# Attention inside a gated block: the query projection reads the raw stream, with weights scaled per tile on GpSimd

### Which function is being tuned?

```python
def _layernorm(x, axis=-1, eps=1e-05):
    m = mean(x); v = var(x)
    return (x - m) / sqrt(v + eps)

def _L0_xattn_ref(Q, K, V, Wq, bq, Wk, bk, Wv, bv, gamma):   # 64 channels, 512 positions
    q = jnp.einsum('oc,bcn->bon', Wq, Q) + bq[None, :, None]
    k = jnp.einsum('oc,bcn->bon', Wk, K) + bk[None, :, None]
    v = jnp.einsum('oc,bcn->bon', Wv, V) + bv[None, :, None]
    energy = jnp.einsum('bcn,bcm->bnm', q, k)
    attention = jax.nn.softmax(energy, axis=-1)
    out = jnp.einsum('bcm,bnm->bcn', v, attention)
    return gamma * out + V

x = x + tanh(g_xattn[0]) * _L0_xattn_ref(_layernorm(x), ctx_4096, ctx_4096, Wq, bq, Wk, bk, Wv, bv, gamma)
x = x + tanh(g_ffn[0]) * _L0_ffn_ref(_layernorm(x), w_gate, w_up, w_down, ri_in, ri_mid)
```

### What does the change do?

The normalised row is `rstd * x + nmr`, with one `rstd` and one `nmr` per channel of a tile. GpSimd multiplies each row of `wq2` (one channel) by that channel's `rstd` into one of two small buffers, and the matmul takes `X` itself. The share of `nmr` is one matmul of `wq2` with all 16 columns of `nmr`, made once; VectorE adds the query bias to it and so fills `qk_bias`, one column per tile, which replaces `col[:, 4:5]` where the bank is read. ScalarE's `normalise` is gone, and `X` gives a moving operand addressed by a register in the loop. The buffers `xn` become the place of the scaled weights.

```diff
-        xn = [xg[i][:, :] for i in range(2)]
+        wq_now = [xg[0][:, i * 2 * QK:(i + 1) * 2 * QK] for i in range(2)]
+        qk_bias = ln_b
...
+        Q_BIAS = PS[0:2 * QK, 7, 256:256 + TILES]
...
             pool.wait_ge(ln_scales, 1)
+            pool.wait_ge(attn_weights_loaded, 6 * 16)
...
+            def scale_wq(ii, u):
+                since(pool, q_projected, ii * 2 + u - 1)
+                nc.gpsimd.tensor_tensor(wq_now[u], wq2, rstd[:, bass.ds(ii * 2 + u, 1)].broadcast_to([P, 2 * QK]),
+                                        ALU.mult).then_inc(wq_scaled[u], 1)
...
                     i1, u1, a1 = later(ii, n // 2, 1)
+                    i3, u3, a3 = later(ii, n // 2, 3)
+                    if n % 2 == 0 and a3 <= ahead:
+                        scale_wq(i3, u3)
...
+            scale_wq(0, 0)
+            scale_wq(0, 1)
+            scale_wq(1, 0)
             split_max(0, 0)
...
             def project_q(ii, u):
-                since(pe, xn_ready[u], ii + 1)
+                since(pe, wq_scaled[u], ii + 1)
                 since(pe, v_upper_ready, ii * 2 + u - 1)
                 since(pe, v_lower_ready, ii * 2 + u - 1)
-                nc.tensor.matmul(PR[0:2 * QK, :], wq2[:, :], xn[u], start=True, stop=True).then_inc(q_projected, 1)
+                nc.tensor.matmul(PR[0:2 * QK, :], wq_now[u], X[:, bass.ds(ii * (2 * N) + u * N, N)],
+                                 start=True, stop=True).then_inc(q_projected, 1)
...
             down_weights_back(0, 4)
+            pe.wait_ge(x_loaded, TILES * 16)
+            pe.wait_ge(ln_scales, 1)
+            nc.tensor.matmul(Q_BIAS, wq2[:, :], nmr, start=True, stop=True).then_inc(q_bias_made, 1)
             project_q(0, 0)
...
-            def normalise(ii, u):
-                since(act, q_projected, ii * 2 + u - 1)
-                t = ii * 2 + u
-                nc.scalar.activation(xn[u], X[:, bass.ds(t * N, N)], ACT.Identity, scale=rstd[:, bass.ds(t, 1)],
-                                     bias=nmr[:, bass.ds(t, 1)]).then_inc(xn_ready[u], 1)
...
-                nc.scalar.activation(qk_hl[u][:, 0:N], PR, ACT.Identity, bias=col[:, 4:5]).then_inc(qk_upper_ready, 1)
+                nc.scalar.activation(qk_hl[u][:, 0:N], PR, ACT.Identity,
+                                     bias=qk_bias[:, bass.ds(ii * 2 + u, 1)]).then_inc(qk_upper_ready, 1)
...
-                    if b == 1:
-                        if a3 <= ahead:
-                            normalise(i3, u3)
-                    elif a1 <= ahead:
+                    if b == 0 and a1 <= ahead:
                         residual_start(i1, u1)
                     exp(ii, n, 1)
...
-            act.wait_ge(ln_scales, 1)
-            act.wait_ge(x_loaded, TILES * 16)
-            normalise(0, 0)
-            normalise(0, 1)
+            act.wait_ge(qk_bias_ready, 2)
             down_weights_upper(0, 4)
             qk_upper(0, 0)
-            normalise(1, 0)
             down_weights_upper(4, IT)
...
             layernorm_scales(1)
+            nc.vector.tensor_copy(qk_bias[2 * QK:P, :], col[2 * QK:P, 4:5].broadcast_to([P - 2 * QK, TILES])).then_inc(qk_bias_ready, 1)
+            dve.wait_ge(q_bias_made, 1)
+            ts(qk_bias[0:2 * QK, :], Q_BIAS, col[0:2 * QK, 4:5], None, ALU.add).then_inc(qk_bias_ready, 1)
+            dve.wait_ge(qk_bias_ready, 2)
...
-                stt(qk_hl[u][:, N:2 * N], PR, col[:, 4:5], qk_hl[u][:, 0:N], ALU.add,
+                stt(qk_hl[u][:, N:2 * N], PR, qk_bias[:, bass.ds(ii * 2 + u, 1)], qk_hl[u][:, 0:N], ALU.add,
                     ALU.subtract).then_inc(qk_lower_ready, 1)
```

More of the change, by code:

```diff
@@ L276, in flamingo_block @@
         ctx_loaded = [sem(f"ctx_loaded{i}") for i in range(2)]
-        xn_ready = [sem(f"xn_ready{i}") for i in range(2)]
+        wq_scaled = [sem(f"wq_scaled{i}") for i in range(2)]
+        q_bias_made = sem("q_bias_made")
+        qk_bias_ready = sem("qk_bias_ready")
         q_projected = sem("q_projected")
@@ L1171, in attention_pass @@
                     i1, u1, a1 = later(ii, u, 1)
-                    i3, u3, a3 = later(ii, u, 3)
                     i1b, n1 = (ii, n + 1) if n < 3 else (ii + 1, 0)
```

### Where does the old version spend its time?

How to read it: one execution, slowest core, us unless ns; L and a number is a source line. 1 busy time by engine, 2 the same in 40 slices (tenths; PEclk the granted TensorE clock), 3 DMA queues, 4 the chain that set the end, 5 groups by cost and what they waited for, 6 DMA issues and landing times.

```text
span 767.6 us, 13385 instructions
## 1 busy us (share of the span) xinstructions
PE 614.5 (80%) x4490; PEld 355.2 (46%) x4490; DVE 615.8 (80%) x1103; ACT 369.4 (48%) x483; POOL 324.6 (42%) x334
## 2 busy tenths in 40 slices
PE   0540176899898988755999999999999449999997
PEld 0530154455554645543555555555555225555553
DVE  0799878689999999877587888788875688888882
ACT  0483177899999999753212221222131123434331
POOL 6567511455656565551321121112100146677761
PEclk9895589999999999995999999999999869999999
DMA  5873651132222222273300000000000001111112
GB/s 151 331 264 157 223 175 34 39 79 69 86 60 87 58 86 61 65 214 116 111 1 0 0 0 0 0 0 0 1 28 1 0 0 56 56 56 55 56 69 70
DMA packets 35768, 55.99 MB, mean 73 GB/s; under 512 B 6304, under 2 KB 20640, under 8 KB 35216
## 3 DMA queue, kind: packets, MB, share of 16 engines
q1 hardware_dynamic: 31648, 37.19, 15.5%
q0 software_dynamic: 4080, 18.29, 7.0%
HBM read 30.94 MB, written 18.22 MB: 64 GB/s over the span
## 4 chain that ended last, share of the span: by engine, by line
PE 37%; DVE 30%; issue 14%; ACT 8%; POOL 4%; DMA 4%; SPq 1%; DVEq 1%; POOLq 0%; ACTq 0%
PE PS L973 20%; PE PS L1032 9%; DVE H L1450 4%; DVE mixed L1424 3%; ACT H L1159 2%; DMA w_gu<-in_w_gu_t,idx_in 2%; DVE XG L1764 2%; DVE XG L1765 2%; POOL w_down L505 1%; PE PS L1019 1%; DVE w_gu L1373 1%; DVE H L1346 1%; DVE XG L1342 1%; POOL H L543 1%; DVE H L1443 1%
## 5 line engine op out<-in xcount | busy, mean ns | idle before, releaser
L973 PE MATMUL PS<-w_gu,mixed 128*128 128x464 f16 (+1 forms) x1152 | 230.2, 359 | 4.1 <-DVE mixed L1650 3.2
L973 PEld LDWEIGHTS PS<-w_gu,mixed 128*128 128x128 f16 x1152 | 112.3, 98 | 113.8 <-issue 10.1
L1032 PE MATMUL PS<-w_down,qa_all 128*128 128x512 f16 (+1 forms) x352 | 105.8, 382 | 3.6 <-DVE mixed L1804 2.5
L560 POOL TENSOR_TENSOR H<-H 128x1024 f16<-128x1024 f32 x32 | 77.2, 2411 | 51.9 <-ACT H L1165 51.2
L1424 DVE TENSOR_REDUCE mixed<-PS 128x2 f32<-128x1024 f32 x64 | 78.0, 1218 | 11.1 <-PE PS L783 6.5
L610 POOL TENSOR_TENSOR qa_all<-qa_all,a_blk 128x512 f32<-128x512 f32 x16 | 16.9, 1057 | 159.6 <-DVE qa_all L1574 159.6
L1248 ACT ACTIVATE mixed<-PS,sc 128x464 f32<-128x464 f32 (+1 forms) x48 | 30.6, 637 | 94.7 <-PE PS L973 94.7
L1159 ACT ACTIVATE H<-PS 128x1024 f32<-128x1024 f32 x64 | 65.7, 1026 | 10.8 <-PE PS L808 9.9
L1657 DVE SCALAR_TENSOR_TENSOR H<-PS,sc,mixed 128x464 f32 (+3 forms) x48 | 33.3, 694 | 43.7 <-ACT mixed L1248 43.6
L827 PEld LDWEIGHTS PS<-mixed,H 128*128 128x128 f16 x1536 | 54.5, 99 | 28.8 <-issue 24.6
L1165 ACT CAST H<-H 128x1024 f16<-128x1024 f32 x64 | 67.1, 1048 | 1.5
(11 more groups left out here) (200 smaller groups left out, 1157.3 us busy)
## 6 DMA issues: line engine op xcount, KB each, us to landing
H<-h_blk SPq DMA_DIRECT2D x192, 32.0 KB, 1.8
wt_scratch<-H SPq DMA_DIRECT2D x10, 512.0 KB, 2.7
H<-in_x SPq DMA_DIRECT2D x16, 256.0 KB, 5.7
qa_all<-in_ctx_in SPq DMA_DIRECT2D x16, 256.0 KB, 2.7
x_scratch<-H SPq DMA_DIRECT2D x16, 256.0 KB, 2.0
xt_scratch<-H SPq DMA_DIRECT2D x16, 256.0 KB, 2.8
xg<-x_scratch SPq DMA_DIRECT2D x16, 256.0 KB, 2.7
out_y<-xg SPq DMA_DIRECT2D x16, 256.0 KB, 2.0
```

The lines of the kernel that those rows point to most:

```text
L560: nc.gpsimd.tensor_tensor(p_lo[slot], p32[half], p_hi[slot], ALU.subtract).then_inc(p_lower_ready[half], 1)
L973: last = nc.tensor.matmul(PS[:, 2 * w + slot, 0:w_n], a[u][:, jt * P:(jt + 1) * P], b[:, cc:cc + w_n], start=(k == 0), stop=(k == 3 * NT - 1))
L1032: last = nc.tensor.matmul(PS[:, 6 + u, :], a[u][0:r, it * P:(it + 1) * P], b[0:r, it * N:(it + 1) * N], start=(it == 0 and k == 0), stop=( ...
```

### How long did it take before?

| what | value |
|---|---|
| time, median of 3 | 768.03 us |
| the profiled execution | 769.35 us, of which the span 767.6 us |
| TensorE busy | 614.5 us (80%) |
| VectorE busy | 615.8 us (80%) |
| ScalarE busy | 369.4 us (48%) |
| GpSimd busy | 324.6 us (42%) |
| granted TensorE clock, mean | 0.93 |

### Did it help?

Change in run time: +1.0%.

The changed kernel takes 775.08 us (median of 5 runs, 774.63 to 778.1); the kernel before took 769.01 us beside it. The ratio is 1.0103, with a 95% interval of 1.0084 to 1.0122, which is about 8 us (6.5 to 9.4); the two medians alone lie 6.1 us apart. The profiled execution took 774.91 us, with a span of 773.0 us against 767.6.

What follows compares the result with a forecast made beforehand. No engine was taken to bound attention alone: over 125 us ScalarE is busy 117.6, VectorE 117.3, TensorE 112.5. The sum was 768.0 - 4.0 (loop) + 0.5 (ahead of attention) = 764.5 us, range 760.5 to 768.0.

Steps and rivals of the forecast that it cites:

- The cost ahead of attention: Ahead of attention: first scaled weights wait behind GpSimd's gather issues, about 4 us shift, 3 us hidden, 0.5 us lost.
- The term of 0.5 us: Ahead of attention: about 1 us of the shift gets through, less the removed third normalisation, taken as 0.5 us.
- The gain in the loop: Attention loop: ScalarE's list 0.81 us shorter per tile, VectorE's 0.31 us wait goes, other waits stay; 13 tiles, 4.0 us.
- the prediction's 0.77 us of idle time per tile: Attention loop: VectorE's list gets no shorter, and VectorE stands only (125 - 117.3) / 10 = 0.77 us per tile.
- GpSimd in the loop: Attention loop: new product has an eighth of the elements of a 1.27 us one; GpSimd idles 1.8 us there; costs nothing.
- The way to slower: Whole kernel: VectorE gives back nothing in the loop, the 4 us shift gets through whole, 772 us; slower had chance 0.12.

### Why was the prediction wrong?

I forecast a gain of 3.5 us, 764.5 us, out of 4.0 us saved in the attention loop and 0.5 us lost ahead of it. The kernel took 775.08 us, 1.0103 of the kernel before, about 8 us more. The main cause of the loss: GpSimd has run a reduction over partitions, and its first ordinary product behind that starts only after a change of its configuration, here 8.07 us behind its last gather issue. The new scaling puts this wait on the path to attention. With the change kept and the reduction made on other engines, the kernel took 767.14 us, 0.9993 of the time before.

**The cost ahead of attention: the step that failed.** It said that the first scaled weights are ready when GpSimd's eleven gather issues end, at 99.24 us, and that most of the 4 us by which this delays the first projection is hidden, since TensorE and VectorE stood 3 us anyway. The second half was right, as far as the times can tell. With the kernel before made to wait at that place for a fill on GpSimd, the projection started at 99.51 us instead of 95.86 and the kernel took 768.11 us, 0.9993 of the time before. The first half was wrong, since the place in GpSimd's list is not the time at which it can run. In the changed kernel the trace shows a change of configuration at 99.3 us and the first product 7.9 us behind it, at 107.24 us. The kernel before has the change of configuration too, at the same time, but needs its first product only at 122.4 us. With the kernel before made to wait for a one-column product in the place of the fill, it took 776.4 us, 1.0079 of the time before (1.0053 to 1.0105). With the change kept and the reduction moved to TensorE and VectorE, the scaling started at 98.57 us. With the change kept and the first three tiles scaled on ScalarE, it took 768.64 us, 1.0002. So the whole loss goes with this wait. The term of 0.5 us was mis-sized: the first exponential of attention came 8.1 us later in the changed kernel, and the product alone cost the kernel before 7.6 us in the medians and 6.1 us by the ratio.

The sign was in the trace of the kernel before in another form. The reduction itself had an idle time of 5.65 us ahead of it, in which GpSimd waited for nothing that the profile shows. The Trainium skill, "GPSIMD Engine Reference", section 2.1 (Instruction dispatch), says that GpSimd's kernels can be loaded at run time and that the first call after a load pays about 6 us with no instruction to be seen in the profile. The trace agrees for the reduction, 5.6 us from configuration to start, and has it longer on the way back, 7.9 us and 8.0 us in two kernels. Why the way back is longer is open; the gathers were still moving then, with a busy share of the transfer engines of 1.03 from 99 to 102 us and 0.33 from 102 to 107 us, though nothing moved from 105 us on, 2 us before the product.

**The gain in the loop.** It said that ScalarE's list gets 0.81 us shorter per tile, that VectorE loses the 0.31 us for which it waited for the values, and that the other waits stay: 13 tiles x 0.31 = 4.0 us. The 0.31 us did go (3.6 us in ten tiles before, 0.4 after). But the other waits did not stay: TensorE's for the stacked halves of queries and keys rose from 4.9 to 8.9 us in ten tiles, ScalarE's for TensorE from 3.5 to 10.1, and VectorE got a new one of 5.2 us for the query and key halves. The time per tile fell by 0.19 us, from 12.55 to 12.36, which over 13 tiles is 2.4 us: this term was mis-sized too, 4.0 for 2.4. With the first three tiles scaled on ScalarE, which takes out the loss ahead of attention, the last tile of attention began its final step 2.4 us earlier than in the kernel before, in one trace of each (338.4 against 340.8 us). The time was 1.0002 of before, with an interval of 1.7 us to either side, so a gain of 2.4 us in the whole kernel is not confirmed.

What held the rest back is in part a ring through one queue: the key projection, the two reads of its bank, the six transfers that stack the halves of a batch, 3.7 us of issues and 1.9 us until they land, and then the scores, which stand ahead of the next key projection in TensorE's list. In the changed kernel these transfers make 23% of the chain that ended last, from 155 to 280 us; in the kernel before none is in it. With four transfers for six and one product left out (its rows hold zeros), the kernel before took 765.99 us and the changed one, its first three tiles scaled on ScalarE, 759.51 us. There the work taken from ScalarE is worth 0.7% by the ratios to the kernel before (0.9963 against 0.9893), 5.4 us, and 0.32 us per tile, 12.55 against 12.23. So the transfers account for 0.13 us per tile, about what the forecast of 0.31 missed. That the forecast's 0.31 and this 0.32 agree may be luck, as the forecast did not know the ring. The other 0.49 of the 0.81 us is not held by these two transfers: with four of them VectorE is busy 120.0 of 125 us and leads the chain that ended last, so its own list is then the limit, at which the prediction's 0.77 us of idle time per tile had pointed.

**GpSimd in the loop.** It said that the new product costs nothing there. It held: it takes 0.29 us, and with only the first three tiles scaled on ScalarE no loss is left (768.64 us). The matmul operand addressed by a register cost nothing that this run shows either.

**The way to slower.** It was named: no gain in the loop and the delay of the start coming through whole. But it was priced with a delay of 4 us, 772 us, since it too took the delay from the place in the list.

### What carries over to other kernels?

A lone small operation on GpSimd is not small when it is the first ordinary one behind a reduction over partitions: look for the configuration events of its queue in the trace, and either keep its consumer away from them (8 us here), or make such a reduction on other engines. When an engine that is busy 94% of the time is relieved, look for what holds the loop just under the old period, rings through transfer queues as well as the lists of the other engines, before the saving is counted. A dummy operation in the kernel before, in the place of the new one, prices a wait without the rest of a change, but it must be of the same kind: a fill and a product at the same place started 8.6 us apart (99.33 and 107.96 us).

### What did the runs show of the hardware?

- A fill and indirect gather issues ran on GpSimd without a change of configuration behind the reduction: the fill at 99.33 us, at once behind the last issue and ahead of the configuration at 99.4 us. A product of one column in its place waited until 107.96 us, 8.0 us behind the configuration at 100.0 us.
- GpSimd's product did not wait for its own gathers to land: with the reduction made on other engines the scaling started at 98.57 us, with the transfers still under way.
